# One of four skip-bias products moved from TensorE to a GpSimd addition in a graph attention kernel

## The diff under test

After its `rstd` of each step, POOL waits until the second pair of the present group has been normalised and adds `bs`, held on all partitions in a new tile, to row tile 2 of that group in `x_in`. TensorE leaves out the bias product for this row tile. VectorE's addition for the second pair also waits for the POOL addition. ScalarE's queue issues one more load for the new tile.

```diff
+    BS_IN_X = 2
...
+        bs_all = sb("bs_all", [P, D])
...
+        s_bs = sem("skip_bias_loaded")
+        s_x_bs = sem("x_with_skip_bias")
...
+            def add_skip_bias(n):
+
+                p, _ = nodes(n == FULL)
+                pool.wait_ge(s_normed[1], n + 1)
+                rows = x_in[n % XR][0:p, BS_IN_X, :]
+                pool.tensor_tensor(rows, rows, bs_all[0:p, :], ALU.add).then_inc(s_x_bs, 1)
+
...
                 if n + AHEAD - 1 < TILES:
                     rstd_of(n + AHEAD - 1)
+                if n == 0:
+                    pool.wait_ge(s_bs, 16)
+                add_skip_bias(n)
                 for m in weighed_in(n - 1):
...
+            act.dma_start(bs_all[:, :], bs[:].partition_broadcast(P)).then_inc(s_bs, 16)
...
                 dve.wait_ge(s_mm[pair], n + 1)
+                if pair:
+                    dve.wait_ge(s_x_bs, n + 1)
                 rows = x_in[n % XR][0:p, 2 * pair:2 * pair + count, :]
...
+                    in_x = 2 * pair + k == BS_IN_X
                     for c in range(KC):
-                        pe.matmul(at, hT_low[pair][:, k, c, 0:p], w_qs[0][:, c, D:2 * D],
-                                  start=False, stop=False)
-                    done = pe.matmul(at, ones2[:, 0:p], bias2[:, 2 * D:3 * D], start=False, stop=True)
+                        done = pe.matmul(at, hT_low[pair][:, k, c, 0:p], w_qs[0][:, c, D:2 * D],
+                                         start=False, stop=in_x and c == KC - 1)
+                    if not in_x:
+                        done = pe.matmul(at, ones2[:, 0:p], bias2[:, 2 * D:3 * D], start=False, stop=True)
                 done.then_inc(s_mm[pair], 1)
```

## The program it belongs to

```python
h = jnp.maximum(_layernorm(x, axis=-1), 0.0)
q = (h @ Wq + bq).reshape(n, H, C)
k = (h @ Wk + bk).reshape(n, H, C)
v = (h @ Wv + bv).reshape(n, H, C)
e = (edge_attr @ We).reshape(-1, H, C)
alpha = jnp.sum(q[dst] * (k[src] + e), axis=-1) / jnp.sqrt(jnp.float32(C))
amax = jax.ops.segment_max(alpha, dst, num_segments=n)
ex = jnp.exp(alpha - amax[dst])
denom = jax.ops.segment_sum(ex, dst, num_segments=n)
alpha = ex / denom[dst]
out = jax.ops.segment_sum((v[src] + e) * alpha[:, :, None], dst, num_segments=n)
out = out.reshape(n, HC) + h @ Ws + bs
return x + out
```

## Where the time went without the edit

| | before |
|---|---|
| median of 3 runs | 887.73 us |
| the profiled execution, its own time | 886.92 us |
| its span in the trace | 884.9 us |
| PE busy | 844.1 us (95%) |
| DVE busy | 792.9 us (90%) |
| ACT busy | 540.9 us (61%) |
| POOL busy | 600.7 us (68%) |
| PE's share of the chain that ended last | 87% |
| bias products of ps_y (L1172) | 391, mean 280 ns each |

### One profiled run, no edit

How to read it: one execution, slowest core, us unless ns; L and a number is a source line. 1 busy time by engine, 2 the same in 40 slices (tenths; PEclk the granted TensorE clock), 3 DMA queues, 4 the chain that set the end, 5 groups by cost and what they waited for, 6 DMA issues and landing times.

```text
span 884.9 us, 17675 instructions
## 1 busy us (share of the span) xinstructions
PE 844.1 (95%) x6415; PEld 798.1 (90%) x6415; DVE 792.9 (90%) x1852; ACT 540.9 (61%) x1152; POOL 600.7 (68%) x508
## 2 busy tenths in 40 slices
PE   0899999999999999999999999999999999999993
PEld 0799999999999999999999999999999999999983
DVE  4688889999999899899999998999999989999982
ACT  1566766666666666666666666666666666666620
POOL 4655647777677677776777777767767777677455
PEclk9999999999999999999999999999999999999997
DMA  7345555566666666676666667676677666667554
GB/s 201 138 143 193 196 161 182 171 208 186 181 199 188 189 191 183 204 196 183 196 195 198 191 185 212 192 184 203 198 189 194 188 206 193 186 206 194 142 95 51
DMA packets 74323, 161.34 MB, mean 182 GB/s; under 512 B 14057, under 2 KB 39772, under 8 KB 74236
## 3 DMA queue, kind: packets, MB, share of 16 engines
q1 hardware_dynamic: 44186, 109.74, 38.8%
q0 software_dynamic: 28352, 48.89, 24.1%
q10 hardware_dynamic: 1698, 1.58, 0.6%
HBM read 98.29 MB, written 64.30 MB: 184 GB/s over the span
## 4 chain that ended last, share of the span: by engine, by line
PE 87%; DVE 4%; issue 2%; POOL 2%; DMA 1%; ACT 1%; ACTq 0%; DVEq 0%; SPq 0%; POOLq 0%
PE ps_y L1165 20%; PE ps_y L1170 10%; PE ps_kv L1180 9%; PE ps_hT L1153 9%; PE ps_y L1172 5%; PE ps_kv L1202 5%; PE ps_kv L1185 5%; PE ps_q L1180 5%; PE ps_sums L1211 5%; PE ps_hT_edge L1125 4%; PE ps_q L1185 3%; PE ps_kv L1205 2%; PE ps_e L1143 2%; PE ps_q L1190 1%; PE ps_kv L1194 1%
## 5 line engine op out<-in xcount | busy, mean ns | idle before, releaser
L520 POOL DMA_INDIRECT x_edge<-in_x,tile_rows x196 | 205.4, 1048 | 179.6 <-PE ps_e L1143 125.9
L647 ACT ACTIVATE normed<-x_in,shift,rstd 128x256 f32<-128x256 f32 x391 | 221.5, 591 | 0.0
L1165 PE MATMUL ps_y<-w_qs_high,hT_high 128*128 128x256 f32 (+1 forms) x782 | 218.5, 302 | 0.0
L1165 PE MATMUL ps_y<-w_qs_low,hT_high 128*128 128x256 f32 (+1 forms) x782 | 202.4, 281 | 0.0
L534 POOL DMA_INDIRECT out_rows<-final,tile_rows x98 | 160.3, 1636 | 34.3 <-issue 20.7
L868 DVE TENSOR_TENSOR hT_low<-ps_hT,hT_high 128x512 fp32r<-128x512 f32 x196 | 133.7, 682 | 31.8 <-ACT hT_high L667 30.8
L1170 PE MATMUL ps_y<-w_qs_high,hT_low 128*128 128x256 f32 (+1 forms) x782 | 155.6, 280 | 0.0
L512 POOL TENSOR_TENSOR rstd<-var_eps,minus_half 128x6 f32<-128x6 f32 x98 | 133.0, 1357 | 31.0 <-DVE var_eps L890 25.9
L1165 PEld LDWEIGHTS ps_y<-w_qs_high,hT_high 128*128 128x128 f32 (+1 forms) x782 | 147.8, 189 | 0.0
L1165 PEld LDWEIGHTS ps_y<-w_qs_low,hT_high 128*128 128x128 f32 (+1 forms) x782 | 147.7, 189 | 0.0
L905 DVE TENSOR_TENSOR x_in<-ps_y,x_in 128x512 f32<-128x512 f32 x196 | 133.1, 679 | 13.5 <-PE ps_y L1172 12.0
(11 more groups left out here) (160 smaller groups left out, 1786.1 us busy)
## 6 DMA issues: line engine op xcount, KB each, us to landing
x_in<-in_x SPq DMA_DIRECT2D x97, 512.0 KB, 6.1
out_rows<-x_in SPq DMA_DIRECT2D x97, 512.0 KB, 3.1
dst_row<-dst_table SPq DMA_DIRECT2D x98, 64.0 KB, 5.2
x_edge<-in_x,tile_rows POOLq DMA_INDIRECT x196
e_in<-in_edge_attr,tile_rows POOLq DMA_INDIRECT x98
out_rows<-final,tile_rows POOLq DMA_INDIRECT x98
final<-dst_table SPq DMA_DIRECT2D x7, 56.0 KB
x_in<-in_x SPq DMA_DIRECT2D x1, 336.0 KB, 5.8
```

Source lines behind the costliest of these rows:

```text
L520: pool.indirect_dma_start(out=to, out_offset=None, in_=table[:, :], in_offset=bass.IndirectOffsetOnAxis(ap=tile_rows[:, n, k:k + 1], axis= ...
L647: done = act.activation(normed[0:p, j, :], x_in[n % XR][0:p, j, :], ACT.Relu, scale=rstd[r][0:p, 2 + j:3 + j], bias=shift[r][0:p, 2 + j:3 ...
L1165: pe.matmul(at, hT[pair][:, k, c, 0:p], w_qs[part][:, c, D:2 * D], start=c == 0 and part == 0, stop=False)
```

## On the chip

About level: a run takes 0.33% more time than it did.

The changed kernel takes 889.9 us (889.39 to 890.95, 6 runs) against 886.62 us before in the same comparison: ratio 1.0033, 95% interval 1.0018 to 1.0049. It is slower by about 3 us, where 877.5 us was forecast.

A forecast was written before the change was run, and what follows sets the result against it. TensorE was taken to set the time: 887.73 us less 98 x 0.12 = 11.8 us gives about 876, and 1.5 us for PE waits on DVE brings it to 877.5 us, range 874.5 to 883.

The forecast's parts named there:

- the 1.5 us allowed: PE waits on DVE, whose extra work comes in some steps of each seven: 1.5 us added to the time.
- the two terms: 98 bias products saved on TensorE at 0.12 us each, 11.8 us, against 1.5 us for PE waits on DVE.
- the rival: The POOL addition stops DVE for all its duration: step 8.48 us, kernel about 904 us; chance 6 in 100.

## Review

### Why the prediction was wrong

The main cause: the POOL addition stops VectorE. While it streams 128 x 256 elements (0.73 us), VectorE operations that start inside it and need two SBUF operands, or are of the tensor-scalar kind from SBUF to SBUF, are held back until it is over. It meets them in two of every seven steps. `keep`, a comparison over 56 x 129 elements, went from 195 to 754 ns and the scan `seg_sum` from 483 to 836 ns (medians of 14), and with the same instructions VectorE was busy 14 us longer than without the addition (805.1 against 791.1 us), about 12 of them in these two. Operations with one SBUF operand kept their times when they met it: the y addition 0.68 us in 48 meetings, the reduction of the scores 0.40 us in 48, the reciprocal 0.93 us in 13. In the two kinds of step in which `keep` and `seg_sum` run, VectorE had only 0.27 and 0.45 us in hand (medians) before TensorE needed the low part of the edge rows, so TensorE waited. With the addition replaced by a power over 128 x 3 elements, which holds POOL even longer (0.84 us), the kernel took 881.1 us and not 889.9.

Point by point:

- A bias product was said to be worth its pitch of 0.12 us in each of 98 steps, 11.8 us, less 1.5 us for new waits on VectorE, so 10.3 us. With the product left out and nothing put in its place the kernel gained 8.6 us by the ratio (0.9903), 7.8 us by the medians and 9.5 us by the trace between its first and last step. Six of seven steps gained 0.12 to 0.14 us; one, of 8.70 us, gained 0.03, since TensorE there waits for VectorE behind the reciprocal. That is about 0.1 us in each of the 14 periods of seven steps, close to the 1.5 us allowed. The mechanism was right and the sum of the two terms too large by 1 to 2.5 us; the start, which differs from trace to trace (first ps_e product at 25.0 to 31.0 us in seven traces), is part of that.
- The addition was put at 0.5 to 0.9 us. It takes 0.73 us. The Trainium skill ("GPSIMD Engine Reference", Elementwise — side-by-side cycle accounting) has 4497 ns for an addition over 2048 elements, from which the estimate was 0.56 us; the trace shows 0.73 us at 256 and decides.
- It was said to hold up neither the y addition nor the next gather. The first is right: no wait of the y addition for it shows in the trace of the change. The second is nearly right: POOL's idle time ahead of that gather fell from 1.27 to 0.44 us and POOL went round in 8.18 us, but with the power, which occupies it for even longer, 77 steps took only 0.9 us more than with nothing added on POOL.
- Two steps failed, and they belong together. VectorE's slack was taken as an average, 0.53 us in every step, with 1.5 us for the uneven work and nothing for the addition; the trace of before shows steps where the result that TensorE waits for is ready only 0.27, 0.45 and 0.13 us early (medians), since the work of a group of tiles falls into three of seven steps. And the rival, that the addition stops VectorE, was set aside at 6 in 100, so that its cost did not enter the sum, because the operations in that stretch "mostly read PSUM". They do in an ordinary step (the low parts and the y additions read PSUM, and their 680 ns did not change). In the other steps the stretch behind `rstd` holds the scans and `keep`, whose operands are all in SBUF.
- The price put on that rival, 904 us, was too high for the same reason: it stopped VectorE for 0.7 us in every step. In fact it is 0.56 and 0.35 us in two steps of seven, and in the others slack or other operands hide it. The addition alone, with all products kept, costs 9.3 us by the medians and 10.2 us by the ratio (1.0115), and about 11.5 us on top of the kernel without the product, which eats up the gain of about 8 us.

The Trainium skill ("SBUF — State Buffer", Who interferes with whom) says that a VectorE instruction with two SBUF inputs contends with a GpSimd instruction that reads SBUF, that a tensor-scalar operation can contend too, through a mode in which it takes both of VectorE's ports, and that one with at most one SBUF input outside such a mode does not. This trace agrees: 483 to 836 ns for the scan, 195 to 754 ns for `keep`, and 680 ns unchanged for the y addition with one operand in PSUM. Its summary has the second of the two to issue fully blocked until the first finishes. That is not borne out for the small power: in that run the scan `seg_sum` started 0.17 us into a POOL power of 0.84 us and took 0.42 us, no longer than where nothing ran beside it.

The chain of waits misled in the trace of the change. It named POOL and its issue gaps for 68% of the span, because POOL there went round almost without waiting for another engine; with POOL busier still, but not streaming, the chain was TensorE's again for 87% and the time was gone.

### What to carry to other kernels

Before moving an elementwise operation to POOL, list what VectorE runs beside it in every kind of step, not only in the ordinary one, and mark the operations that take all operands from SBUF: each that starts inside it is late by up to what is left of the POOL operation. Then ask for the slack of just those steps, by the end of VectorE's result against the start of the product that reads it; an average busy share hides it. A growth in an engine's busy time at an unchanged number of instructions is the sign of such a stop, and swapping the operation for one that occupies the engine without streaming tells it from a queue that is full.

### What the hardware showed that was not expected

- A VectorE operation of only six elements per partition can be stopped as long as a large one: with the addition moved ahead of `rstd` in two of seven steps, `var_eps` took 0.62 us in place of 0.17 when it met the addition, and up to 0.81 us.
- POOL's power goes by elements: 1.36 us for six per partition and 0.84 us for three. The first does not slow VectorE in the trace of before (the scan `run_max` met it 13 times in each of its two uses and took 0.41 us), nor the second in the run that put it beside the scans.
- Not explained: in the changed kernel two of the 14 `keep` began 0.44 and 0.37 us before the record of the addition and still lasted until it was over, 1.28 and 1.18 us, while `run_max`, begun 0.27 us before it, took its usual 0.40 us.
